# Gated graph steps: the last step's messages parked in DRAM, and another order of VectorE's round

**Profiler page.** How to read it: one execution, slowest core, us unless ns; L and a number is a source line. 1 busy time by engine, 2 the same in 40 slices (tenths; PEclk the granted TensorE clock), 3 DMA queues, 4 the chain that set the end, 5 groups by cost and what they waited for, 6 DMA issues and landing times. The chain is left out here.

```text
span 8585.6 us, 101871 instructions
## 1 busy us (share of the span) xinstructions
PE 4939.6 (58%) x19115; PEld 3368.4 (39%) x19115; DVE 4982.0 (58%) x18193; ACT 2967.7 (35%) x6054; POOL 4719.4 (55%) x4692
## 2 busy tenths in 40 slices
PE   6577710077774444445438537600399988887764
PEld 5556610045663333335325334400255533333332
DVE  3789910044882112236673274399777778877754
ACT  3023300012771001135301001188666655555422
POOL 0057837765556767745565574555666532222577
PEclk9988855555885555555555555555699999999877
DMA  6157752223771101157412322255566654454322
GB/s 210 51 186 232 227 117 55 57 68 89 187 187 33 22 20 23 22 142 142 102 41 70 111 50 58 83 191 190 168 202 204 195 164 156 157 158 137 108 75 62
DMA packets 875942, 1020.01 MB, mean 119 GB/s; under 512 B 271546, under 2 KB 527119, under 8 KB 874914
## 3 DMA queue, kind: packets, MB, share of 16 engines
q1 hardware_dynamic: 673746, 781.47, 31.6%
q0 software_dynamic: 145216, 158.58, 8.0%
q10 hardware_dynamic: 56720, 77.30, 2.6%
HBM read 555.10 MB, written 474.45 MB: 120 GB/s over the span
## 5 line engine op out<-in xcount | busy, mean ns | idle before, releaser
L1016 PE MATMUL pass_sum_ps<-pass_scaled,pass_same 128*128 128x136 f32 (+1 forms) x784 | 278.4, 474 | 883.2 <-DVE pass_carry L1000 709.2
L1045 ACT COPY pass_sums<-pass_sum_ps 128x129 f32<-128x129 f32 (+2 forms) x980 | 241.3, 246 | 1562.4 <-PE pass_sum_ps L1029 1528.9
L1029 PE MATMUL pass_sum_ps<-pass_sums,pass_carry 1*128 1x129 f32 (+2 forms) x1960 | 740.3, 479 | 48.4 <-ACT pass_sums L1045 48.4
L1016 PE MATMUL pass_sum_ps<-pass_rowbuf,pass_same 128*128 128x129 f32 (+1 forms) x1176 | 420.4, 475 | 430.3 <-DMA pass_rowbuf<-hid_a,pass_stage_gather 288.4
L1304 POOL TENSOR_TENSOR pass_ln_rstd<-pass_ln_ve,minus_half 128x4 f32<-128x4 f32 x294 | 331.9, 1129 | 560.2 <-DVE pass_ln_ve L1297 508.4
L2471 PE MATMUL pass_gate_ps<-pass_node_h,w_hid 128*128 128x512 f32 x1176 | 606.2, 641 | 41.5 <-ACT pass_new L2505 41.5
L2693 POOL DMA_INDIRECT pass_msgs<-h,slot_ref x392 | 408.2, 1041 | 320.4 <-PE pass_turn_ps L1262 164.0
L1029 PEld LDWEIGHTS pass_sum_ps<-pass_sums,pass_carry 1*128 1x128 f32 x1960 | 487.5, 308 | 243.0 <-issue 118.5
L2520 ACT ACTIVATE pass_new<-pass_new,b_in 128x512 f32<-128x512 f32 x441 | 317.8, 721 | 717.5 <-DVE pass_new L2590 383.0
L1016 PEld LDWEIGHTS pass_sum_ps<-pass_scaled,pass_same 128*128 128x128 f32 x784 | 193.1, 315 | 946.9 <-DVE pass_carry L1000 585.3
L951 POOL DMA_INDIRECT agg_dst<-pass_sums,pass_stage_scatter x392 | 409.6, 1045 | 268.4 <-ACT pass_sums L1045 134.6
(11 more groups left out here) (281 smaller groups left out, 14865.7 us busy)
## 6 DMA issues: line engine op xcount, KB each, us to landing
h<-pass_rows_out SPq DMA_DIRECT2D x294, 256.0 KB
pass_agg<-agg_dst SPq DMA_DIRECT2D x196, 272.0 KB
pass_xin<-in_x_dram SPq DMA_DIRECT2D x196, 256.0 KB
x<-pass_x_sb ACTq DMA_DIRECT2D x196, 256.0 KB
pass_xin<-x SPq DMA_DIRECT2D x196, 256.0 KB
pass_rows_in<-x SPq DMA_DIRECT2D x196, 256.0 KB
h_turned<-pass_node_new SPq DMA_DIRECT2D x196, 256.0 KB
pass_node_h<-h_turned SPq DMA_DIRECT2D x196, 256.0 KB
```

Of the source, the lines that this page charges most:

```text
L1016: nc.tensor.matmul(sum_ps[:, u, 0:wide], same[:, half, u, :], scaled[:, half, u, 0:wide], start=True, stop=False)
L1029: ins = nc.tensor.matmul(sum_ps[:, u, 0:wide], carry[0:1, half, u, :], prev, start=False, stop=True)
L1045: ins = nc.scalar.copy(sums[:, half, u, 0:wide], sum_ps[:, u, 0:wide])
```

**Starting point.**

| | before |
|---|---|
| median of 3 runs | 8527.02 us (8523.68 to 8529.4) |
| profiled execution's own time | 8587.37 us |
| its span | 8585.6 us |
| TensorE busy | 4939.6 us (58%) |
| VectorE busy | 4982.0 us (58%) |
| ScalarE busy | 2967.7 us (35%) |
| GpSimd busy | 4719.4 us (55%) |

**Task.**

```python
def _gru_cell(m, h, w_ih, w_hh, b_ih, b_hh):
    gi = m @ w_ih.T + b_ih
    gh = h @ w_hh.T + b_hh
    gi_r, gi_z, gi_n = jnp.split(gi, 3, axis=-1)
    gh_r, gh_z, gh_n = jnp.split(gh, 3, axis=-1)
    r = jax.nn.sigmoid(gi_r + gh_r)
    z = jax.nn.sigmoid(gi_z + gh_z)
    n = jnp.tanh(gi_n + r * gh_n)
    return (1.0 - z) * n + z * h
...
for i in range(NUM_STEPS):
    m = h @ W[i]
    msg = edge_weight[:, None] * m[src]
    agg = jax.ops.segment_sum(msg, dst, num_segments=n_nodes)
    h = _gru_cell(agg, h, w_ih, w_hh, b_ih, b_hh)
...
x = _layernorm(x + _L3_gnn_ref(x, edge_index, edge_weight, ...), axis=-1)
```

**Change tried.**

- `early` goes from 80 to 60: 60 final node tiles are mixed into step 1, and 38 come behind it.
- The last step's messages are fetched into half of the message buffers (three) from five rounds after step 1's last kept tile, one slot tile a round, stored by SyncE in a DRAM array (`park`) and loaded again by SyncE four rounds ahead of their tile (`load_msgs`) into the other three buffers.
- In a round of VectorE the gate product and its sum now stand ahead of the residual sum, the moments and the scaling of messages; messages are scaled three tiles ahead and not two.
- Waits are written as `wait_ge` at the instructions, with the helper class giving the semaphore and the value.

```diff
-    early = 80
+    early = 60
...
+    ahead = g.dram("msgs_ahead", [EP, D])
+    HALF = MSGS // 2
...
+        last_cells = [i for i in cells if i.final]
+        msgs_there = Line(g, "msgs_there", [i for i in cells if not i.final], MSGS, 16 * NJ, "pool_dma")
+        ahead_there = Line(g, "msgs_ahead", last_cells, HALF, 16 * NJ, "pool_dma")
+        ahead_stored = Line(g, "msgs_parked", last_cells, HALF, 16, "dma")
+        ahead_back = Line(g, "msgs_back", last_cells, HALF, 16, "dma")
...
+        def msgs_of(item):
+
+            if item.final:
+                return msgs[:, HALF + item.t % HALF]
+            return msgs[:, msgs_there.at(item) % MSGS]
+
+        def half_free(eng, half, k):
+
+            if k < HALF:
+                place = max(p for p in range(len(msgs_there.items)) if p % MSGS == half * HALF + k)
+                eng.wait_ge(*a_turned.this(msgs_there.items[place]))
...
+        for p, item in enumerate(cells):
+            if item.final:
+                time += 1
+            elif p >= MSGS:
+                time = max(time, cells[p - MSGS].n + 1)
+            if item.step and item.t == 0:
+                time = max(time, kept[last_kept[item.step - 1]].n + 5)
+            fetch_time.setdefault(time, []).append(item)
...
+                def park(time):
+                    for item in fetch_time.get(time, []):
+                        if item.final:
+                            sp.wait_ge(*ahead_there.this(item))
+                            sp.dma_start(rows_of_slot(ahead, item), flat(msgs[:, item.t % HALF])).then_inc(*ahead_stored.inc(item))
+
+                def load_msgs(item):
+                    if item is None or not (item.slot and item.final):
+                        return
+                    half_free(sp, 1, item.t)
+                    if item.t >= HALF:
+                        if a_turned.at(item) >= HALF:
+                            sp.wait_ge(*a_turned.back(item, HALF))
+                    sp.wait_ge(*ahead_stored.this(item))
+                    sp.dma_start(flat(msgs_of(item)), rows_of_slot(ahead, item)).then_inc(*ahead_back.inc(item))
...
                 for time in times(-4, tail):
...
                     load_rows(at(time), 2)
+                    park(time - 1)
+                    load_msgs(at(time + 4))
...
-                    msgs_there.this(v, item)
-                    rows = msgs[:, msgs_there.at(item) % MSGS]
+                    v.wait_ge(*(ahead_back if item.final else msgs_there).this(item))
+                    rows = msgs_of(item)
...
                     mix(at(time - 1))
-                    skip(at(time - 3))
                     spreads(at(time - 4))
                     add(at(time - 1))
-                    moments(at(time - 3))
-                    scale_msgs(at(time + 2))
-                    averages(at(time - 3))
                     gated(at(time))
                     pre(at(time))
+                    skip(at(time - 3))
+                    moments(at(time - 3))
+                    scale_msgs(at(time + 3))
+                    averages(at(time - 3))
...
-                    a_turned.back(pool, item, MSGS)
+                    if item.final:
+                        half_free(pool, 0, item.t)
+                        if ahead_stored.at(item) >= HALF:
+                            pool.wait_ge(*ahead_stored.back(item, HALF))
+                        there, to = ahead_there, msgs[:, item.t % HALF]
+                    else:
+                        if a_turned.at(item) >= MSGS:
+                            pool.wait_ge(*a_turned.back(item, MSGS))
+                        there, to = msgs_there, msgs_of(item)
```

More of the change, by code:

```diff
@@ L2199, in at, with inc, value, this @@
         return self.place[item]
-    def inc(self, ins, item, by=None):
-        return ins.then_inc(self.c[self.at(item) % self.slots].sem, self.k if by is None else by)
-    def wait(self, eng, place):
+    def inc(self, item, by=None):
+        return self.c[self.at(item) % self.slots].sem, self.k if by is None else by
+    def value(self, place):
         c = self.c[place % self.slots]
[L2206 to L2219, removed]
+        return c.sem, c.base + (place // self.slots + 1) * self.k
+    def this(self, item):
+        return self.value(self.at(item))
+    def back(self, item, m):
+        return self.value(self.at(item) - m)
+    def upto(self, last):
+        return [self.value(place) for place in range(max(0, self.at(last) - self.slots + 1), self.at(last) + 1)]
     def up(self):
@@ L2321, in row_buf_free @@
             if not item.final:
-                rows_stored.back(eng, item, OUT)
+                if rows_stored.at(item) >= OUT:
+                    eng.wait_ge(*rows_stored.back(item, OUT))
             elif not item.slot:
-                out_stored.back(eng, item, NORMED)
+                if out_stored.at(item) >= NORMED:
+                    eng.wait_ge(*out_stored.back(item, NORMED))
         def out_there(item):
@@ L2355, in gru_pass @@
         tail = LN_GROUP + 9
+        last_kept = [max(k for k, i in enumerate(kept) if i.step == s) for s in range(2)]
+        fetch_time, time = {}, -4
+        for p, item in enumerate(cells):
[6 more added lines that the diff above has]
+            fetch_time.setdefault(time, []).append(item)
         with g.block() as block:
@@ L2372, in load_state @@
                         if k >= H_IN:
-                            diff_there.this(sp, nodes[k - H_IN])
-                        node_h_stored.this(sp, node[item.step - 1][item.t])
-                        node_h_there.inc(sp.dma_start(state(item), h_turned_d[item.step][item.t]), item)
+                            sp.wait_ge(*diff_there.this(nodes[k - H_IN]))
+                        sp.wait_ge(*node_h_stored.this(node[item.step - 1][item.t]))
+                        sp.dma_start(state(item), h_turned_d[item.step][item.t]).then_inc(*node_h_there.inc(item))
                     if item.slot:
-                        summed.back(sp, item, MASKS)
-                        goes_on_there.inc(sp.dma_start(
+                        if summed.at(item) >= MASKS:
+                            sp.wait_ge(*summed.back(item, MASKS))
+                        sp.dma_start(
                             goes_on[:, goes_on_there.at(item) % MASKS, :],
-                            bcast(slots.goes_on[item.t * NJ:(item.t + 1) * NJ, :].rearrange("a q -> (a q)"), P)), item)
+                            bcast(slots.goes_on[item.t * NJ:(item.t + 1) * NJ, :].rearrange("a q -> (a q)"), P)).then_inc(*goes_on_there.inc(item))
                 def load_rows(item, step):
@@ L2388, in load_rows @@
                             before = rows_in_items[p - IN]
-                            (skipped if before.final else h_turned).this(sp, before)
-                        rows_there.inc(sp.dma_start(flat(residual(item)), rows_of(g.x3, item)), item)
+                            sp.wait_ge(*(skipped if before.final else h_turned).this(before))
+                        sp.dma_start(flat(residual(item)), rows_of(g.x3, item)).then_inc(*rows_there.inc(item))
                     elif item.slot and item.final:
@@ L2422, in put_out @@
                         if not item.slot:
-                            out_scaled.this(sp, item)
+                            sp.wait_ge(*out_scaled.this(item))
                             if item.t == TILES - 1:
-                                out_stored.this(sp, node[2][TILES - 2])
-                            out_stored.inc(sp.dma_start(rows_of(out, item), row_buf(item)), item)
+                                sp.wait_ge(*out_stored.this(node[2][TILES - 2]))
+                            sp.dma_start(rows_of(out, item), row_buf(item)).then_inc(*out_stored.inc(item))
                 for time in times(-4, tail):
@@ L2435, in _ @@
                     load_rows(at(time), 2)
+                    park(time - 1)
+                    load_msgs(at(time + 4))
                 for line in (rows_stored, out_stored, node_h_stored, slot_x_stored):
-                    line.upto(sp, line.items[-1])
+                    for value in line.upto(line.items[-1]):
+                        sp.wait_ge(*value)
             @block.tensor
@@ L2444, in turns @@
                     if item.step == 0:
-                        (slot_x_there if item.slot else rows_there).this(pe, item)
-                        h_copied.back(pe, item, 1)
-                        h_turned.inc(turn(g, turn_ps[:, 0], residual(item)), item)
+                        pe.wait_ge(*(slot_x_there if item.slot else rows_there).this(item))
+                        if h_copied.at(item) >= 1:
+                            pe.wait_ge(*h_copied.back(item, 1))
+                        turn(g, turn_ps[:, 0], residual(item)).then_inc(*h_turned.inc(item))
                     if item.slot:
-                        scaled.this(pe, item)
-                        summed.back(pe, item, 1)
```

(102 more changed lines are left out.)

115 lines of the change are left out of this document (56 added, 59 removed).

**Predicted.** The prediction took GpSimd to bound the closing slot rounds of the kernel before, and summed 8527 - 152 + 31 - 36 = 8370 us, between 8285 and 8465, with faster at 0.92.

**After the run.** The edit saved 2.6% of the run time.

The kernel after takes 8305.85 us (median of 4 runs, 8303.36 to 8306.97) beside 8525.35 us for the kernel before: the ratio is 0.9743, with a 95% interval of 0.9726 to 0.9759. That is 219.5 us less.

The account below looks back on a forecast made before the run.

Parts of the forecast that it names:

- -152: Closing slot rounds: with the fetches moved beside 38 node rounds, 554 us become 402 us, -152 us.
- +31: Final node rounds: SyncE's in-order queue stretches some 33 from 5.45 us to GpSimd's pace, about 6.3 us: +31 us.
- The forecast of 7.6 us a round for VectorE: Closing slot rounds: VectorE with small waits takes an estimated 7.6 us a round, in 41 rounds.
- GpSimd keeps about 6 us a round: Closing slot rounds: GpSimd's remaining work once the fetches leave, about 6 us a round.
- 20 moved tiles cost the same in either place: Step 1 and node rounds: the 20 node tiles moved out of step 1 cost much the same in either place.
- The new order saves 36 us: Step 1: VectorE's reordered work fills its 0.79 us tanh wait, 0.6 us for each of 60 final tiles, -36 us.
- Step 0 gains nothing: Step 0: TensorE is already full there, so no gain.
- The way to a slower end: Node and slot rounds: each park holds back loads for a fetch's whole latency, about 8560 us; slower had 0.05.

**Why the prediction was right, and where it was mis-sized.**

The time was forecast at 8370 us, within 8285 to 8465, and measured at 8305.85 us: the direction and the range hold, the gain was 219.5 us and not 157. The gain has two causes of about the same size, measured apart. Parking (the last step's messages fetched early and kept in a DRAM array), with 20 node tiles moved behind step 1 to stand beside these fetches, takes 1.37% (115 us) with VectorE's old order kept: GpSimd had set the pace of the closing slot rounds, the last 48, with eight transfers a round (11.3 us), and has four from the seventeenth of them on. VectorE's new order alone takes 1.21% (106 us), mostly by work put into its wait for ScalarE's tanh. The product of the two ratios is 0.9744, the whole change 0.9743.

In the stretches of the traces, parking took 120.4 us where its two terms, -152 and +31, sum to -121. That closeness is partly luck, as both terms were off by some 24 us and in opposite directions. All that the forecast missed lies in the order: 101 us, and not 36.

**GpSimd bounds the closing slot rounds, and moving the fetches out of them saves 152 us.** The mechanism was right. With half of the placements (GpSimd's transfers of finished rows into the output) left out, work that no other engine waits for in these rounds, a round fell from 11.3 to 8.9 us, close to the 2.6 us taken from GpSimd. The size came out smaller: with the parking alone the closing rounds went from 500.3 to 378.1 us, and with the drain behind them, from the last gate product to the end, from 559.2 to 431.5 us, -128 us. The forecast took all 49 rounds of before at 11.3 us, 554 us, but the first sixteen, where few placements are due, took 8.7 us on average. The forecast of 7.6 us a round for VectorE was met (7.6 us) in that run, where GpSimd waited for VectorE; with the new order it is 6.95 us. That GpSimd keeps about 6 us a round was too low: with its issue time it has 6.6 us with the parking alone and 6.9 us in the kernel after, where it is full again.

**GpSimd stretches the node rounds, +31 us; 20 moved tiles cost the same in either place.** Roughly right, though the forecast's own 33 rounds at some 0.85 us more make 28 us. With the parking alone step 1 fell by 108 us, 5.4 us a tile moved, and the node rounds, those of the final node tiles behind step 1, rose by 115 us, so 7 us is left of the stretch. The 20 node rounds of before held one stall of 20 us on VectorE, while GpSimd issued 24 fetches in a row ahead of a power of the layer norm, and after spreads those fetches. The forecast left that stall out; without it the 20 rounds take 5.5 us each, and 40 of them at the 6.1 us measured are stretched by some 26 us, an estimate from these times. GpSimd is full in them: 181.23 us busy and 41.2 us of issue in 224 us. The forecast blamed SyncE's queue for the coupling; in those 224 us of the kernel after SyncE waited only 18.1 us for fetches to park, and ScalarE 89.0 us for GpSimd's powers.

**The new order saves 36 us: this is the term that was mis-sized.** The forecast counted 0.6 us for each of 60 final tiles. Alone, the order took 101.5 us from the gated steps: 86 in step 1 with its 80 final tiles, 15.8 in step 0, 11.5 in the node rounds, less 11.7 given back in the closing rounds and the drain, where GpSimd sets the pace. On top of the parking it took 101.3 us. In step 1 a round with a layer norm got 0.74 us shorter and, which the forecast left out, a round without one 0.20 us, because the scaling of messages fills the tanh wait too. With the parking alone VectorE sets the closing rounds, and the order took 18.8 us more there (378.1 to 359.3 us). They now take VectorE's own 6.95 us, and GpSimd, with 6.9 us, leaves next to no room below that.

**Step 0 gains nothing, as TensorE is already full.** Wrong: it gained 15.8 us of 670. TensorE was shown busy 199.08 of 200 us, yet each turning of messages waited for VectorE's scaling; starts, not busy time, show 0.29 us lost a slot tile. With the scaling alone moved one tile ahead, that wait is gone and step 0 gained 14.1 us. The Trainium skill, "Perfetto Trace Analysis", section "Identifying the Most-Contended Engine", says that matmul busy share is not a good measure of how close TensorE is to its limit; this trace agrees, with 99.5% busy and 2.4% still to be had.

**The way to a slower end, SyncE's in-order queue holding loads back for each fetch**, did not come about: the node rounds took 6.0 us, not 11. Its price was also added up wrongly: from the forecast's own 5.45 and 11.3 us of before, 33 node rounds at 11 us and 49 slot rounds at 10 us, with the 36 us of the order, give about 8610 us and not 8560.

**What to carry to other kernels.**

Compare an engine's load stage by stage: GpSimd idled 8.6 of 10.9 us in the node rounds and was the bound right behind them, with work that could have been done earlier but for buffers. A round trip through DRAM made the buffers, and most of its worth came with enough rounds of other work to stand beside (49 us with 20 node rounds, 120 us with 40).

In an engine that runs in order, put the work that waits for nothing behind the instruction that starts another engine's answer; filling a wait of 0.79 us a round took some 80 us, 0.9% of the kernel, out of step 1 here (86 us in all, of which scaling one tile further ahead brings 5 by itself). And when a bound is lifted, look at once at the next one: the same order was worth nothing in the closing rounds before the parking, and 19 us after it, until GpSimd and VectorE were both full.

**What was not expected of the hardware.**

- TensorE at 99.5% busy and full granted clock still held 0.29 us of hidden wait a slot tile. Busy time did not show it; the distance between starts did (1.16 us before, 0.87 after), and so did the waits of its weight loads, 37 of 0.3 us in 500 us.
- An indirect transfer holds GpSimd for about 1.0 us and is followed by 0.30 us before the next, for fetches (1041 ns) and placements (1014 ns) of the kernel before alike, whereas a fetch's data lands 2.5 to 5.1 us after issue in the kernel after. The Trainium skill, "Perfetto Trace Analysis", section "DMA Instruction — SWDGE (GPSIMD)", says that the end shown for such an instruction is the end of writing descriptors, not of moving data; the fetch's two durations here agree. In the closing rounds of the kernel after, with VectorE busy 97% of the time, a placement took 1148 ns on average; no run shows why.
- In the closing rounds TensorE's mean granted clock was 0.81 of full speed before (a mean over its two levels, 1.2 and 2.4 GHz), where it was busy 124.83 of 200 us, and 0.98 after, where it was busy 201.52 of 223. It bounded neither kernel there: before GpSimd was full, after GpSimd and VectorE.
